# First-layer edge sort of a four-layer graph network: bf16 masks with the edge column innermost, the rank by one maximum, offset rows on spare partitions, values in three bf16 parts

## What was changed

The edges are laid out as 125 partitions of 3200, in 128 chunks of 125 x 25. All marks are bf16 and have the edge column `t` innermost, against iotas that are stored at full size. The count is summed for all chunks in PSUM, one row a chunk. The place step works on all chunks at once, with the chunk on the partition, and stores the start places as two bf16 rows a chunk in DRAM (`ranks_d`); a DMA brings them to partitions 125 and 126 of `hot`, so that one product gives rank and start place together. Its weights have 6144 (`P * SW`) on the diagonal, so the own block has the largest value, and one maximum over the blocks takes the place of the picks and sums. The value is carried in three bf16 parts (low, middle, high), placed as 144 bf16 columns, and VectorE sums the three parts on the way out of PSUM. ScalarE has no work left here.

```diff
-FIVE = 5
+QP = 125
+LS = E // QP
+CS = LS // T
+KC = 100
+RB = 5
+KB = KC // RB
...
+def part_loop(eng, body):
+    for j in range(HEAD):
+        body(j, j % RING, j // RING)
+    with eng.Fori(0, (CS - HEAD - RING) // RING) as i:
+        for v in range(RING):
+            j = HEAD + v
+            body(i * RING + j, j % RING, i + j // RING)
+    for j in range(CS - RING, CS):
+        body(j, j % RING, j // RING)
...
+    ranks_d = dram("ranks_d", [CS, 2, KC * T], BF16)
...
+    src_s = src.rearrange("(p l) -> p l", p=QP)
+    dst_s = dst.rearrange("(p l) -> p l", p=QP)
...
+            kinds = sb(c0, "kinds", [QP, LS + T], BF16)
+            parts = sb(c0, "parts", [QP, CS, 3, T], BF16)
+            move_by = sb(c0, "move_by", [KC, CS, 2], BF16)
+            first_group = sb(c0, "first_group", [KC, CS])
...
+            iota_t = sb(c0, "iota_t", [P, P, T], BF16)
+            iota_c = sb(c0, "iota_c", [P, SW, T], BF16)
...
+            def columns(ap, k0, k1):
+                return ap[:, k0:k1, :].rearrange("p k t -> p (k t)")
+            def mark(dve, hot, j):
+                return dve.tensor_tensor(hot[0:QP, :, :], iota_t[0:QP, 0:KC, :],
+                                         bc(kinds[:, bass.ds(j * T, T)], 1, [QP, KC, T]), ALU.is_equal)
+            counts_ps = psum[:, 0:RB * 512].rearrange("p (b x) -> p b x", b=RB)[:, :, 0:KB * T]\
+                .rearrange("p b (k t) -> p b k t", t=T)
...
+                chosen = sb(c, "chosen_row", [P, 2 * P], BF16)
+                hot = [sb(c, f"hot{r}", [P, KC, T], BF16) for r in range(RING)]
...
+                @block.tensor
+                def _(pe):
+                    def body(j, r, n):
+                        hold(pe, s_hot, j + 1)
+                        for b in range(RB):
+                            last = pe.matmul(bank[b][:, 0:KB * T], lhsT=chosen[:, bass.ds(P - 1 - j, P)],
+                                             rhs=columns(hot[r], b * KB, (b + 1) * KB),
+                                             start=isinstance(j, int) and j == 0,
+                                             stop=isinstance(j, int) and j == CS - 1)
+                        last.then_inc(s_cnt, 1)
+                    part_loop(pe, body)
...
+                    step(dve.memset(kinds[:, LS:LS + T], 0.0))
+                    step(dve.memset(chosen[:, :], 0.0))
+                    step(dve.memset(chosen[0:QP, P - 1:P], 1.0))
+                    for r in range(RING):
+                        step(dve.memset(hot[r][:, :, :], 0.0))
...
+                    step(dve.tensor_copy(iota_c[:, :, :], bc(iota_f[:, 0:SW], 2, [P, SW, T])))
+                    step(dve.tensor_scalar(iota_t[:, :, :], bc(iota_f[:, :], 2, [P, P, T]), float(P), None, ALU.add))
...
+                    step(floor_div(dve, loc_i[:, :], src_i[:, :], K))
+                    step(dve.scalar_tensor_tensor(src_i[:, :], loc_i[:, :], -float(K), src_i[:, :], ALU.mult, ALU.add))
+                    step(dve.tensor_scalar(kinds[:, 0:LS], src_i[:, :], float(P), None, ALU.add))
+                    def body(j, r, n):
+                        if since(j, RING):
+                            dve.wait_ge(s_cnt, j - (RING - 1))
+                        mark(dve, hot[r], j).then_inc(s_hot, 1)
+                    part_loop(dve, body)
+                    by_part = lambda ap: ap.rearrange("p (j t) -> p j t", t=T)
+                    step(dve.tensor_scalar(parts[:, :, 0, :], by_part(loc_i[:, :]), 1.0, None, ALU.add))
+                    step(floor_div(dve, loc_i[:, :], dst_i[:, :], BK))
+                    step(dve.tensor_scalar(parts[:, :, 2, :], by_part(loc_i[:, :]), float(BK * BK), None, ALU.mult))
+                    step(dve.scalar_tensor_tensor(dst_i[:, :], loc_i[:, :], -float(BK), dst_i[:, :], ALU.mult, ALU.add))
+                    step(dve.tensor_scalar(parts[:, :, 1, :], by_part(dst_i[:, :]), float(BK), None, ALU.mult))
...
+                @block.sync
+                def _(sp):
+                    sp.wait_ge(s_ro, 1)
+                    sp.dma_start(ranks_d.rearrange("j h x -> j (h x)"),
+                                 halves_b[:, :, :, :].rearrange("p h k t -> p (h k t)")).then_inc(s_rd, 16)
+                    sp.wait_ge(s_rd, 16)
...
+                @block.tensor
+                def _(pe):
+                    pe.wait_ge(s_tot, 1)
+                    pe.matmul(bank[5][:, 0:KC], lhsT=above[:, :], rhs=tot[:, :], start=True, stop=True).then_inc(s_sum, 1)
+                    pe.matmul(bank[6][:, 0:KC], lhsT=ones[:, :], rhs=tot[:, :], start=True, stop=True).then_inc(s_sum, 1)
...
+                    step(dve.tensor_reduce(tot[:, :].rearrange("p (b k) -> p b k", b=RB), counts_ps, AX, ALU.add))
+                    dve.sem_inc(s_tot, 1)
+                    step(dve.tensor_copy(by_bank(place)[:, :, :, 1:T], counts_ps[:, :, :, 0:T - 1]))
...
+                    step(dve.tensor_tensor_scan(closed[:, :], one, tiles[:, :], 0.0, ALU.mult, ALU.add))
...
+                    step(dve.scalar_tensor_tensor(place[:, :, 0], firsts[:, :], float(GS), low[:, :], ALU.mult, ALU.add))
+                    flat = lambda ap: ap[:, :, :].rearrange("p k t -> p (k t)")
+                    step(dve.tensor_tensor_scan(flat(place), flat(follow), flat(place), 0.0, ALU.mult, ALU.add))
+                    step(floor_div(dve, high_i[:, :, :], place[:, :, :], D))
+                    step(dve.scalar_tensor_tensor(halves_b[:, 0, :, :], high_i[:, :, :], -float(D), place[:, :, :],
+                                                  ALU.mult, ALU.add))
+                    step(dve.tensor_scalar(halves_b[:, 1, :, :], high_i[:, :, :], float(D), None, ALU.mult))
+                    dve.sem_inc(s_ro, 1)
...
+                    step(floor_div(dve, move_i[:, :], move_f[:, :], BK))
+                    step(dve.tensor_scalar(move_by[:, :, 0], move_i[:, :], float(BK), None, ALU.mult))
+                    step(dve.scalar_tensor_tensor(move_by[:, :, 1], move_i[:, :], -float(BK), move_f[:, :],
+                                                  ALU.mult, ALU.add))
...
+                place = sb(c, "place", [P, T])
+                to_row_i = sb(c, "to_row_i", [P, T], I32)
+                to_row = sb(c, "to_row", [P, T], BF16)
+                to_col = sb(c, "to_col", [P, T], BF16)
+                row_hot = [sb(c, f"row_hot{r}", [QP, P, T], BF16) for r in range(RING)]
+                col_hot = sb(c, "col_hot", [QP, SW, T], BF16)
+                col_val = [sb(c, f"col_val{r}", [QP, 3, SW, T], BF16) for r in range(RING)]
+                begun = [sb(c, f"begun{r}", [KC, P * SG], BF16) for r in range(RING)]
+                target = [sb(c, f"target{r}", [P, SG], I32) for r in range(RING)]
+                moved = sb(c, "moved", [P, SG])
+                rows = [sb(c, f"s_rows{r}", [P, SW]) for r in range(RING)]
+                s_base = [sem(f"sort_bases{r}") for r in range(RING)]
+                s_zero, s_w, s_hot, s_rk, s_ext, s_put, s_out, s_row, s_beg, s_tg, s_to = (
...
+                block = c.enter_context(nc.Block())
+                placed_ps = bank[5][:, 0:3 * SW]
+                target_ps = bank[7][:, P:P + 2 * SG].rearrange("p (i h) -> p i h", h=2)
...
+                @block.sync
+                def _(sp):
+                    def body(j, r, n):
+                        if since(j, RING):
+                            sp.wait_ge(s_rk, j - (RING - 1))
+                        else:
+                            sp.wait_ge(s_zero, j + 1)
+                        sp.dma_start(hot[r][QP:QP + 2, :, :].rearrange("p k t -> p (k t)"),
+                                     ranks_d[bass.ds(j, 1), :, :].rearrange("j h x -> (j h) x")).then_inc(s_base[r], 16)
+                    part_loop(sp, body)
...
+                    step(pool.memset(rank_f[:, :], 1.0))
+                    step(pool.affine_select(out=rank_f[:, :], in_=rank_f[:, :], compare_op=ALU.is_gt, fill=0.0,
+                                            base=0, pattern=[[1, P]], channel_multiplier=-1))
+                    step(pool.affine_select(out=rank_f[:, :], in_=rank_f[:, :], compare_op=ALU.not_equal,
+                                            fill=float(P * SW), base=0, pattern=[[-1, P]], channel_multiplier=1))
+                    step(pool.affine_select(out=rank_f[:, :], in_=rank_f[:, :], compare_op=ALU.is_gt, fill=1.0,
+                                            base=QP, pattern=[[0, P]], channel_multiplier=-1))
+                    step(pool.affine_select(out=rank_f[:, :], in_=rank_f[:, :], compare_op=ALU.is_gt, fill=0.0,
+                                            base=QP + 2, pattern=[[0, P]], channel_multiplier=-1))
...
-                        if since(j, 2):
-                            hold(pe, s_row, j - 1)
+                        if since(j, 1):
+                            hold(pe, s_row, j)
                         for t in range(T):
-                            last = pe.matmul(bank[2 + r][:, 0:SW], lhsT=row_hot[r][:, t, :], rhs=col_val[r][:, t, :],
```

(158 more changed lines are left out.)

240 lines of the change are left out of this document (53 added, 187 removed).

## The computation

```python
def _L0_gnn_ref(node_emb, edge_index, W1, b1, W2, b2, Wg, bg):
    src, dst = (edge_index[0], edge_index[1])
    pair_emb = jnp.concatenate([node_emb[src], node_emb[dst]], axis=-1)
    h = jax.nn.relu(pair_emb @ W1 + b1)
    interaction = h @ W2 + b2
    gate = jax.nn.sigmoid(interaction @ Wg + bg)
    gated = interaction * gate
    N = node_emb.shape[0]
    summed = jax.ops.segment_sum(gated, src, num_segments=N)
    counts = jax.ops.segment_sum(jnp.ones((src.shape[0],), dtype=gated.dtype), src, num_segments=N)
    pooled = summed / jnp.maximum(counts, 1.0)[:, None]
    return pooled
...
x = _layernorm(x + _L0_gnn_ref(x, edge_index, ...), axis=-1)
x = _layernorm(x + _L1_gnn_ref(x, ...), axis=-1)
x = _layernorm(x + _L2_gnn_ref(x, ...), axis=-1)
x = _layernorm(x + _L3_gnn_ref(x, ...), axis=-1)
```

## Where the time went without the edit

| | |
|---|---|
| median of 3 runs | 25034.33 us |
| lowest, highest | 24978.86, 25037.37 us |
| the profiled execution, span | 24973.99 us, 24972.3 us |
| busy: PE, DVE, ACT, POOL | 7023.3, 11352.6, 4179.9, 16561.6 us |
| 480 to 870 us (mostly the count loop): PE, DVE busy | 295.16, 357.88 us |
| 870 to 920 us (place step): PE, DVE busy | 15.96, 30.31 us |
| 920 to 3230 us (sort loop): PE, DVE, POOL busy | 2155.69, 2043.49, 574.42 us |

### One profiled run, no edit

How to read it: one execution, slowest core, us unless ns; L and a number is a source line. 1 busy time by engine, 2 the same in 40 slices (tenths; PEclk the granted TensorE clock), 3 DMA queues, 4 the chain that set the end, 5 groups by cost and what they waited for, 6 DMA issues and landing times. The chain is left out here.

```text
span 24972.3 us, 188144 instructions
## 1 busy us (share of the span) xinstructions
PE 7023.3 (28%) x43949; PEld 5584.5 (22%) x44000; DVE 11352.6 (45%) x16760; ACT 4179.9 (17%) x5305; POOL 16561.6 (66%) x17374
## 2 busy tenths in 40 slices
PE   2899989999980000000000000000000052000000
PEld 2777767777760000000000000000000021000000
DVE  3988866666665555554222222322222253222223
ACT  0000011111112333331111111111111132111111
POOL 3122267777767777776777777777777735777775
PEclk9999987777775555555555555555555576555555
DMA  5000011111123333332222222122222254222221
GB/s 213 1 1 1 1 21 28 28 28 28 28 31 101 106 107 107 107 107 61 53 54 54 54 54 53 41 54 54 54 54 54 54 225 157 54 54 54 54 54 42
DMA packets 860111, 1555.73 MB, mean 62 GB/s; under 512 B 472618, under 2 KB 496814, under 8 KB 841234
## 3 DMA queue, kind: packets, MB, share of 16 engines
q0 software_dynamic: 586720, 661.37, 15.0%
q10 hardware_dynamic: 81025, 530.68, 5.1%
q1 hardware_dynamic: 192049, 360.70, 4.1%
HBM read 782.37 MB, written 769.18 MB: 62 GB/s over the span
## 5 line engine op out<-in xcount | busy, mean ns | idle before, releaser
L1091 POOL DMA_INDIRECT G<-tabB_d,idx x3240 | 3083.7, 952 | 1005.6 <-issue 975.7
L1440 POOL DMA_INDIRECT c2e_G<-tabH_d,c2e_idx x3125 | 2978.2, 953 | 970.5 <-issue 951.9
L1440 POOL DMA_INDIRECT c1e_G<-tabH_d,c1e_idx x3125 | 2978.2, 953 | 970.4 <-issue 951.9
L1440 POOL DMA_INDIRECT e_G<-tabG_d,e_idx x3125 | 2972.1, 951 | 965.4 <-issue 952.0
L1440 POOL DMA_INDIRECT e_G<-y_d,e_idx x3125 | 2955.3, 946 | 989.6 <-issue 951.6
L1583 PE MATMUL psum<-ident,fin_c 128*128 128x128 f32 x4 | 1.5, 487 | 8124.3 <-PEq L169 8124.3
L1583 PE MATMUL psum<-ident,fin 128*128 128x128 f32 x4 | 1.5, 486 | 7949.1 <-PEq L169 7949.1
L881 POOL DMA_INDIRECT sorted_d<-s_rows,target x375 | 580.6, 1548 | 2150.9 <-DVE target L991 1502.7
L1583 PEld LDWEIGHTS psum<-ident,fin_c 128*128 128x128 f32 x4 | 1.0, 311 | 8124.7 <-issue 8124.7
L1583 PEld LDWEIGHTS psum<-ident,fin 128*128 128x128 f32 x4 | 1.0, 311 | 7949.9 <-issue 7949.9
L1530 DVE COPY e_wd<-e_contc 128x25 f32<-128x25 f32 x125 | 24.5, 196 | 2947.6 <-DMA e_G<-y_d,e_idx 2947.6
(11 more groups left out here) (506 smaller groups left out, 21154.5 us busy)
## 6 DMA issues: line engine op xcount, KB each, us to landing
state_d<-e_rows ACTq DMA_DIRECT2D x250, 825.0 KB, 3.7
y_d<-yb SPq DMA_DIRECT2D x98, 2048.0 KB, 6.3
state_d<-c1e_rows ACTq DMA_DIRECT2D x125, 825.0 KB, 3.7
state_d<-c2e_rows ACTq DMA_DIRECT2D x125, 825.0 KB, 3.7
firstrows_d<-zeros ACTq DMA_DIRECT2D x32, 3125.0 KB, 16.6
e_Br<-firstrows_d SPq DMA_DIRECT2D x125, 800.0 KB, 4.4
G<-tabB_d,idx POOLq DMA_INDIRECT x3240
e_G<-tabG_d,e_idx POOLq DMA_INDIRECT x3125, 2.6
```

The lines of the kernel that those rows point to most:

```text
L1091: pool.indirect_dma_start(out=G[r][:, t, :], out_offset=None, in_=tabB_d, in_offset=bass.IndirectOffsetOnAxis(ap=idx[r][:, t:t + 1], axis= ...
L1440: pool.indirect_dma_start(out=G[r][:, t, :], out_offset=None, in_=table, in_offset=bass.IndirectOffsetOnAxis(ap=idx[r][:, t:t + 1], axis=0))\
```

## A guess before measuring

VectorE was to bound the sort loop at 12.2 us a chunk, 1560 us in all; 25,034 less 750 (sort) and 30 (count), with place step and new constants cancelling, gave about 24,240 us, range 23,970 to 24,560.

## Measured

New time over old: 0.9594, so faster.

The changed kernel takes 24009.49 us (median of 4 runs, 24004.01 to 24018.19) against 25035.85 us before (median of 4, 24978.86 to 25038.44): a ratio of 0.9594, 95% interval 0.9582 to 0.9606, or 1026 us less.

What follows compares the result with a forecast made beforehand.

Steps and rivals of the forecast that it cites:

- That VectorE would set the pace: Sort loop after the change: TensorE finishes inside VectorE's turn, which sets the pace at 12.2 us a chunk, 750 us saved.
- TensorE's turn: Sort chunk after the change: five 500-column products, about 2.4 us, and 25 bf16 placements of 144 columns, bounded by 7.5 us.
- The rival: Old kernel's sort loop: float32 placements set the pace; bf16 alone saves 4.4 us or more a chunk, 550 to 850 us.
- The forecast's account of that turn: Sort chunk before: after five rounds of pick and sum, 6.6 us of marks and products while TensorE spends 10.9 us on placements.
- That all-bf16 operands would halve the two-tensor operations: Sort chunk: 10,500 elements of marks and products take 5.7 us, not 11.4, if all-bf16 operands run two elements a cycle.
- the way to no gain: Sort chunk: two-tensor operations stay at 1.09 ns in bf16 with rows of 25; chunk 17.9 us, time about 24,990 us.
- The price of the maximum: Sort chunk: maximum over 2500 elements across a stride takes 4.3 us; if no dearer than contiguous, total about 24,050 us.
- The count: Count loop before the sort: goes from mark-bound 339 us to about 310 us, bound by TensorE.
- The place step: Between count and sort loops: saves some ten us more.
- The constants and the load: Start of the first layer: new constants cost back the some ten us that the place step saves.

## Looking back

### Why the prediction was right, and where two terms were mis-sized

**Main cause.** The time fell by 1026 us because VectorE, which the sort loop hangs on, has less to do in each chunk: a chunk went from 18.45 to 11.17 us and the loop from 2326 to 1444 us. The count loop, which hangs on VectorE's mark as well, gave another 145 us. Of the 7.3 us that a sort chunk lost, the larger part comes from finding the places: the five rounds of product and sum took 6.7 us and another 1.8 us of waits in and ahead of them, and the one maximum takes 2.8 us. The four operations with two tensors (block mark, row mark, column mark, value product) fell from 9.0 to 6.3 us, though they make 10,500 elements now and made 8050. All the rest of a chunk grew by about 1.1 us.

Both parts were put back alone. With float32 operands put back into the marks and the value product, the kernel took 24,801 us, 835 us more than the changed kernel would on that chip. With the single maximum put back to one product and one sum a chunk, it took 24,594 us, 628 us more. The two are prices of single parts against the changed kernel and not shares of the gain: the changed kernel also does more on VectorE, a value product of 3600 elements where the old one had 1200, which at the old rate would take 3.9 and not 1.4 us.

**That VectorE would set the pace: right.** The forecast had TensorE's turn, 9.9 us, end inside VectorE's, 12.2 us. The trace has VectorE busy 93% of the loop and waiting 2.2 us in all for the ranks, and with 12 of the 25 placements of each chunk left out the time did not move (ratio to the kernel before 0.9593 against 0.9594). The rival, that float32 placements had been the bound, fell: with bf16 placements alone in the old kernel they went from 10.9 to 1.16 us a chunk, and the time fell by 52 us, 0.2%. Before, the engines took turns of nearly the same length, so shortening TensorE's gave next to nothing. The forecast's account of that turn was short in one place: it had VectorE spend 6.6 us on marks and products beside the 10.9 us of placements, but with the block mark these take 9.0 us. That TensorE's new turn came out near its forecast (2.27 us for the ranks, 0.24 us for the targets and 6.56 us for the placements, 9.1 us) is luck in part: the granted clock was 0.53 there, which the forecast had not considered, and at 1.00, in the new count, five products of the same 500 columns took 1.23 us where 2.4 us were forecast.

**That all-bf16 operands would halve the two-tensor operations: right in kind.** Forecast were 5.7 us a chunk for 10,500 elements, measured are 1.52 + 0.80 + 1.89 + 2.11 = 6.32 us, or 0.60 ns an element, where float32 had 1.09. The 0.6 us of difference, 128 times, are about 80 us too few in the sum. The condition has two sides, and each was run alone: float32 iotas with the edge column innermost gave 3492 ns for the row mark, as before the change, and bf16 operands with the old order gave 2711 ns for the block mark, as before. Rows of an odd 25 elements, which the forecast named as the way to no gain, did not stop it. The Trainium skill, in "VectorE: DVE Perf Modes", section "Mode 2×_1P — pack two bf16 into one 32-bit read", asks for 16-bit data, a step of 1 or -1 and an alignment to 4 bytes. On type and step the trace and both runs agree. On the alignment they do not: a row of 25 bf16 is 50 bytes long, so the rows of every second chunk start off a 4-byte boundary, and the count's mark took 1.51 us in chunks of either kind.

**The price of the maximum: mis-sized.** The forecast took 4.3 us for 2500 elements read across a stride, from a strided sum out of SBUF at 1.8 ns an element (which would be 4.5 us; the product was 0.2 us short). Measured are 2.76 us, 1.10 ns an element, the contiguous rate. The 1.5 us of difference, 128 times, are about 200 us. The row was the wrong one because it reads SBUF: the strided sum put back over the same shape in SBUF took 4.93 us. The Trainium skill has a price for such hops in SBUF, in "Vector Engine (DVE) Microarchitecture Reference", section "5.2 Measured stream behaviour on trn2": 1.73 ns an element where one of two sources hops 4 KiB at every element. The 1.97 ns here, for a sum at a step of 100 bytes, lie above it.

**The count: mis-sized.** The forecast had it bound by five products of 500 columns at 2.4 us, and saving 30 us. Measured are 1.23 us for the five, so the mark at a pace of 1.42 us bounds it, and the count saved 145 us. The step that failed was to read TensorE's pace off the mean duration of a 490-column product (581 ns; five of them would be 2.9 us, and how 2.4 us came of it is not said): here a product lasts 374 ns and the next one starts about 215 ns after it, so that they overlap.

**Small terms.** The place step gave 7 us where ten were forecast. The constants and the load cost 12.7 us where about ten were forecast; most of it is a longer wait for the load, 13.54 us against 4.86 us, as below. Together: 883 + 145 + 7 - 13 = 1022 us, against 780 forecast. The saving that was forecast was too low by 133 us in the sort loop, where the maximum's 200 us and the marks' 80 us pull against each other, and by 115 us in the count.

### What to carry to other kernels

Where two engines take turns of nearly equal length, price a change by the longer turn that is left: TensorE's placements could fall by nine tenths and give 0.2%, and the gain came only with VectorE's own operations. What the pacing engine waits for the other, here 39.5 us in the whole loop, tells beforehand about how much the other could give. To double a two-tensor VectorE operation, change type and layout together, so that no operand repeats one element along the innermost dimension; either alone gave nothing. Take the price of a strided read from a row of the same memory, and that of products that follow one another from the spacing of their starts and not from the duration of one.

### What the runs showed of the hardware that was not expected

A stride costs VectorE in SBUF and not in PSUM: 2500 float32 elements at a step of 25 took 4926 ns out of SBUF (a sum) and 2756 ns out of PSUM (a maximum). The operation is not the reason. In the changed kernel's place step a sum of 2500 contiguous float32 out of PSUM takes 2.76 us, as the strided maximum does, and in its sort loop a sum of 144 float32 at a step of 48 out of PSUM takes 301 ns, where 1.97 ns an element would come to 284 ns on top of the 150 ns that an operation on 3 elements takes:

```profile
737.24 2.76 DVE L813 TENSOR_REDUCE tot<-psum 128x100 f32<-128x2500 f32 x1 [0.94 <-PEq L189]
```

```profile
L972 DVE TENSOR_REDUCE s_rows<-psum 128x48 f32<-128x144 f32 x128 | 38.5, 301 | 6.5 <-PE psum L930 6.5
```

VectorE's block mark now holds up GpSimd. Of the 384 indirect DMAs of the new sort loop, 87 take over 1.8 us and up to 2.78 us. All 87 begin during a block mark, whose two inputs lie in SBUF, and end some 1.4 us after it; with float32 marks, which last 2.77 us, they take up to 4.03 us. The 207 that begin during the maximum out of PSUM take 1.54 to 1.64 us. So do 238 that begin during the block mark in the old kernel with bf16 placements, where the mark reads its iota from PSUM (1.54 to 1.62 us). In order of time, of the changed kernel:

```profile
1519.29 1.51 DVE L701 TENSOR_TENSOR hots<-iota_t,kinds 125x2500 bf16<-125x2500 bf16 x1
1519.46 2.76 POOL L909 DMA_INDIRECT sorted_d<-s_rows,target  x1 [0.30 <-issue]
```

It has no price here, as VectorE sets the pace.

The tiles of 125 partitions loaded slowly. The same 3.2 MB of edge numbers came mostly at 409 to 436 GB/s into 128 partitions, with the 16 DMA engines busy for nine tenths of the time, and at 121 to 140 GB/s into 125, with the engines busy for two to three tenths. In the changed kernel the first operation behind the load waited 13.54 us for it, in the kernel before 4.86 us. In order of time, of the changed kernel:

```profile
510.15 0.34 SPq L722 DMA_DIRECT2D dst_i<-in_dst  x1
...
535.97 1.83 DVE L693 TENSOR_SCALAR loc_i<-src_i 125x3200 int32<-125x3200 int32 x1 [13.54 <-DMA dst_i<-in_dst]
```

and of the kernel before:

```profile
511.14 0.43 SPq L694 DMA_DIRECT2D dst_i<-in_dst  x1
...
520.94 1.79 DVE L675 TENSOR_SCALAR blk_of<-src_i 128x3125 int32<-128x3125 int32 x1 [4.86 <-DMA dst_i<-in_dst]
```

A third of the rate and of the busy share fits a rule of the Trainium skill, "DMA: Bandwidth & Descriptors", section "Why a DMA increments its semaphore by 16 and not by 1": a transfer is spread over the largest number of DMA engines up to 16 that divides the slowest dimension of both sides. By that rule, which gives 16 for 128 partitions, the estimate for 125 is 5. No run here took another size to test it.

The granted clock of TensorE was 1.00 of full speed (2.4 GHz) through the whole sort loop of before, with TensorE busy 93%, and 0.53, near the lower level of 1.2 GHz, through that of the changed kernel, busy 79%. It was 1.00 in the new count, busy 86%, and 0.50 from the first products behind it, after an idle stretch of some 13 us. A low busy share alone does not explain it: the kernel before with bf16 placements had 1.00 at 43% busy. The cause stays open. It had no price here, since VectorE sets the pace; it shows in the ranks, whose products start 415 ns apart and last 616 ns in the sort loop, against 215 ns and 379 ns for products of the same 500 columns in the count.
